# Tile 1's second chunk pair by eight plain products, one chunk's difference made on GpSimd during tile 2, and the half tile in chunk pairs

## The diff under test

The half tile is worked in chunk pairs on VectorE and ScalarE (`half_inter`, `half_quantise`, `half_silu`, `half_magnitude`), so that two chunks' 64 rows share an operation of 128 rows. `low_flags(1, 1, 1)` stands between the two pairs. The attention output of the last batch (`attn_high`, `attn_low`) is copied after tile 2. Tile 1's second chunk pair takes eight plain products of chunks 2 and 3, so it needs neither the sums of tokens nor the difference of chunk 3. That difference is made on GpSimd alone, all four parts, after the plain product that reads its place (`x3_used`), with the maximum reduction for tile 3 between them; its first user is tile 2. The flag of tile 2 is reduced on VectorE in place of GpSimd, from rows that TensorE transposes. The order of tile 1 on VectorE and ScalarE is written out (`first_tile`), with the quantisation of chunk 0 in tile 2.

```diff
@@ -559,11 +559,15 @@
             pool.wait_ge(t_step, MADE_FIRST)
             for k in range(HK):
                 more_token_sums(k)
-            pool.wait_ge(gu_ready, B)
-            for i, k in enumerate(range(T3_DVE, HK)):
-                other_sum(i, k)
-            low_parts(2, 0)
-            for n in range(3, IT + HT):
+
+            pool.wait_ge(x3_used, 1)
+            for k in range(2):
+                other_sum(k)
+            reduce_max(EARLY_FLAGS + QKV, 1 - EARLY_FLAGS % 2)
+            for k in range(2, HK):
+                other_sum(k)
+            low_parts(EARLY_FLAGS, EARLY_FLAGS % 2)
+            for n in range(EARLY_FLAGS + 1, IT + HT):
                 reduce_max(n + QKV, 1 - n % 2)
                 low_parts(n, n % 2)
 
...
@@ -669,7 +673,9 @@
                                                   start=(j == 0 and i == 0), stop=(j == TT - 1 and i == 2))
                     mm.then_inc(pv_ready, 1)
 
-            SUMS = (True, True)
+            def summed(n, p):
+                return not (isinstance(n, int) and n == 1 and p == 1)
+
             low_reg = pe.alloc_register("low_parts")
             low_reg1 = pe.alloc_register("low_parts1")
             tile_low = [pe.alloc_register(f"tile_low{i}") for i in range(2)]
...
@@ -753,7 +759,7 @@
             load_flag(0)
             for c in range(B):
                 if c >= 2:
-                    pe.wait_ge(inter_ok, c - 1)
+                    pe.wait_ge(silu_ok, c - 1)
                 half_job(ps[:, 2 + c % 2, :], c % 2, c).then_inc(gu_ready, 1)
                 if c == 1:
                     transpose_probs(B - 1)
...
@@ -806,6 +812,8 @@
                 if not isinstance(n, int):
                     pe.wait_ge(inter_ok, 2 * unit_count(n, p, 0))
                 multiply(a, weights(par, 0, 0), tokens(2 * p, 0), start=True)
+                if isinstance(n, int) and n == 2 and p == 0:
+                    low_rows(2, 0, sum_bank(0, 1))
                 if not (isinstance(n, int) and p == 0):
 
                     pe.wait_ge(part2_ok, unit_count(n, p, 0))
...
@@ -833,15 +840,15 @@
                     pe.wait_ge(part3_ok, unit_count(n, p, 0))
                 if p == 0:
                     pe.wait_ge(s_step, 4 * n)
-                if isinstance(n, int):
+                if isinstance(n, int) and summed(n, p):
                     pe.wait_ge(t_step, T1_STEPS if p else T_STEPS)
 
                 def low():
                     with pe.If_ne(tile_low[par], 0):
-                        if SUMS[p]:
+                        if summed(n, p):
...
@@ -849,22 +856,30 @@
                             add_low(b, par, (weights(par, 1, 0, True), tokens(c, 0)),
                                     (weights(par, 1, 1, True), tokens(c, 1)))
 
-                w, x = (weight_sum(par, 0), token_sum(p, 0)) if SUMS[p] else (weights(par, 1, 0), tokens(c, 0))
+                w, x = (weight_sum(par, 0), token_sum(p, 0)) if summed(n, p) else (weights(par, 1, 0), tokens(c, 0))
                 multiply(b, w, x, start=True, between=low).then_inc(part5_ready, 1)
 
             def gate_1_first(n, p, par):
 
                 pe.wait_ge(gate0_ok, unit_count(n, p, 1))
-                if SUMS[p]:
+                if summed(n, p):
                     multiply(sum_bank(par, p), weight_sum(par, 1), token_sum(p, 1))
                 else:
-                    multiply(sum_bank(par, p), weights(par, 0, 1), tokens(2 * p + 1, 1), start=True)
+                    c = 2 * p + 1
+
+                    def low():
+                        with pe.If_ne(tile_low[par], 0):
+                            add_low(sum_bank(par, p), par, (weights(par, 0, 0, True), tokens(c, 0)),
+                                    (weights(par, 0, 1, True), tokens(c, 1)))
+
+                    multiply(sum_bank(par, p), weights(par, 0, 0), tokens(c, 0), start=True,
+                             between=low).then_inc(x3_used, 1)
 
             def gate_1_second(n, p, par):
 
                 c, b = 2 * p + 1, Z_BANK
                 pe.wait_ge(part5_ok, unit_count(n, p, 1))
-                if SUMS[p]:
+                if summed(n, p):
 
                     with pe.If_ne(tile_low[par], 0):
                         multiply(b, weight_sum(par, 0), token_sum(p, 0), start=True)
...
@@ -872,21 +887,16 @@
                                 (weights(par, 0, 0, True), tokens(c, 1)), (weights(par, 0, 1, True), tokens(c, 1)))
                     mm = multiply(b, weight_sum(par, 3), tokens(c, 1))
                 else:
-                    def low():
-                        with pe.If_ne(tile_low[par], 0):
-                            add_low(b, par, (weights(par, 0, 0, True), tokens(c, 0)),
-                                    (weights(par, 0, 1, True), tokens(c, 1)))
-
-                    mm = multiply(b, weights(par, 0, 0), tokens(c, 0), start=True, between=low)
+                    mm = multiply(b, weights(par, 0, 1), tokens(c, 1), start=True)
                 mm.then_inc(part3_ready, 1)
 
             def up_1_second(n, p, par):
 
                 pe.wait_ge(gate1_ok, unit_count(n, p, 1))
-                if SUMS[p]:
+                if summed(n, p):
                     if isinstance(n, int) and n == 1 and p == 0:
                         pe.wait_ge(t3_ok, 16)
-                    elif isinstance(n, int) and n == 1:
+                    elif isinstance(n, int) and n == 2 and p == 1:
                         other_sums_made()
                     mm = multiply(sum_bank(par, p), weight_sum(par, 2), tokens(2 * p + 1, 0))
                 else:
...
@@ -1402,66 +1412,73 @@
                 quantise(job_number(n, p, 1), 1, act_q[:, par, c * CH:(c + 1) * CH])
 
 
-            for c in range(B):
-                buf, j = c % 2, c
-
-                dve.wait_ge(silu_ok, j + 1)
-                r = ROWS[c % 2]
-                nc.vector.tensor_tensor(sig0[r, buf, :], sig0[r, buf, :], mag[r, buf, :],
-                                        ALU.mult).then_inc(inter_ok, 1)
-                if c == 0:
-                    prob_t_low(B - 1)
-                if c == B - 1:
-                    gate_0(1, 0, 1)
-                quantise(j, buf, act_q[r, HALF_SLOT, c * CH:(c + 1) * CH], r)
-                if c == 2:
-                    attn_low(B - 1)
-                    low_flags(1, 1, 1)
-
-
-            dve.wait_ge(attn_lo_ok, B * DT)
-
-            def other_sum(k):
-
-                w = t3_work
-                if k > 0:
-                    dve.wait_ge(t3_step, 5 * k)
-                nc.vector.tensor_tensor(w, xn[:, 3, 0, k, :], xn[:, 3, 0, HK + k, :], ALU.subtract).then_inc(t3_step, 1)
-                dve.wait_ge(t3_step, 5 * k + 1)
-                nc.vector.tensor_tensor(w, w, xn[:, 3, 1, k, :], ALU.add).then_inc(t3_step, 1)
-                dve.wait_ge(t3_step, 5 * k + 2)
-                nc.vector.tensor_tensor(w, w, xn[:, 3, 1, HK + k, :], ALU.subtract).then_inc(t3_step, 1)
-                dve.wait_ge(t3_step, 5 * k + 3)
-                nc.vector.tensor_copy(xn[:, 3, 0, k, :], w).then_inc(t3_step, 1)
-                dve.wait_ge(t3_step, 5 * k + 4)
-                nc.vector.tensor_tensor(xn[:, 3, 1, k, :], w, xn[:, 3, 0, k, :], ALU.subtract).then_inc(t3_step, 1)
-
-            def first_half(n, par, before, prepare):
-
-                if before is None:
-
-                    dve.wait_ge(t_step, MADE_FIRST + 22 * T3_DVE)
-                    dve.wait_ge(gu_ready, B)
-                    other_sum(0)
+            def half_inter(i):
+                dve.wait_ge(silu_ok, 2 * i + 2)
+                nc.vector.tensor_tensor(sig0[:, i, :], sig0[:, i, :], mag[:, i, :], ALU.mult).then_inc(inter_ok, 2)
+
+            def half_quantise(i):
+
+                done = 2 * i + 2
+                dve.wait_ge(mag_ok, done)
+                nc.vector.tensor_scalar(rnd, mag[:, i, :], HALVES_UP, HALVES, ALU.add, ALU.max).then_inc(rnd_ok, 2)
+                dve.wait_ge(rnd_ok, done)
+                nc.vector.tensor_scalar(tmp, rnd, HALVES_DOWN, ONES, ALU.subtract, ALU.add).then_inc(floor_ok, 2)
+                dve.wait_ge(floor_ok, done)
+                dve.wait_ge(sgn_ok, done)
+                nc.vector.scalar_tensor_tensor(sgn[:, i, :], tmp, ONES_DOWN, sgn[:, i, :],
+                                               ALU.subtract, ALU.mult).then_inc(signed_ok, 2)
+                dve.wait_ge(signed_ok, done)
+                for e in range(2):
+                    c = 2 * i + e
+                    nc.vector.tensor_scalar(act_q[ROWS[e], HALF_SLOT, c * CH:(c + 1) * CH], sgn[ROWS[e], i, :],
+                                            127.0, -128.0, ALU.min, ALU.max).then_inc(q_ok, 1)
+
+            half_inter(0)
+            prob_t_low(B - 1)
+            half_quantise(0)
+            low_flags(1, 1, 1)
+            half_inter(1)
+            gate_0(1, 0, 1)
+            half_quantise(1)
+
+            def first_tile():
+
+                gate_1(1, 0, 1)
+                gu_scales(2, 0)
+                gate_0(1, 1, 1)
```

(170 more changed lines are left out.)

13 lines of the change are left out of this document (6 added, 7 removed).

## The computation

```python
# x: (4, 512, 1024); Wqkv: (1024, 768); w_gate, w_up: (2752, 1024), ternary; w_down: (1024, 2752)
xn = layernorm(x)
# attention: qkv = xn @ Wqkv + bqkv; softmax(q k^T / 16) v; @ Wo + bo
# feed-forward:
xf = xn / 128.0
gate = einsum('bsh,ih->bsi', xf, w_gate)
up = einsum('bsh,ih->bsi', xf, w_up)
inter = silu(gate) * up
inter_q = trunc(clip(inter * 128.0, -128.0, 127.0))
down = einsum('bsi,hi->bsh', inter_q, w_down)
out = trunc(clip(down * 128.0, -128.0, 127.0))
return x + attention + out
```

## Baseline

| what | value |
|---|---|
| median of three runs | 946.53 us |
| profiled execution | 945.15 us, span 943.4 us |
| TensorE matmul busy | 921.6 us (98%), 4532 matmuls |
| VectorE busy | 790.8 us (84%) |
| ScalarE busy | 580.5 us (62%) |
| GpSimd busy | 178.4 us (19%) |
| chain that ended last | TensorE 86%, VectorE 7%, DMA 3%, ScalarE 2% |

### One profiled run, no edit

How to read it: one execution, slowest core, us unless ns; L and a number is a source line. 1 busy time by engine, 2 the same in 40 slices (tenths; PEclk the granted TensorE clock), 3 DMA queues, 4 the chain that set the end, 5 groups by cost and what they waited for, 6 DMA issues and landing times.

```text
span 943.4 us, 13812 instructions
## 1 busy us (share of the span) xinstructions
PE 921.6 (98%) x4532; PEld 446.5 (47%) x4532; DVE 790.8 (84%) x1457; ACT 580.5 (62%) x852; POOL 178.4 (19%) x236
## 2 busy tenths in 40 slices
PE   7999999998999999999999999999999999999997
PEld 6566565653444444444444444444444343444443
DVE  7888596577988888888888888888888878998975
ACT  5553434646677766666666666677767555566651
POOL 0008999999000000000000000000000000000000
PEclk8999999998999999999999999999999999999999
DMA  7420200102011111111111111111123774444421
GB/s 269 164 90 1 90 0 22 46 1 90 14 66 64 65 68 67 67 67 67 67 67 67 67 67 67 67 67 67 67 87 114 321 292 157 157 156 156 156 100 45
DMA packets 18745, 87.79 MB, mean 93 GB/s; under 512 B 2320, under 2 KB 3600, under 8 KB 12688
## 3 DMA queue, kind: packets, MB, share of 16 engines
q1 hardware_dynamic: 18704, 87.24, 25.2%
HBM read 67.84 MB, written 18.35 MB: 91 GB/s over the span
## 4 chain that ended last, share of the span: by engine, by line
PE 86%; DVE 7%; DMA 3%; ACT 2%; issue 1%; SPq 0%; ACTq 0%; DVEq 0%
PE ps L789 52%; PE ps L980 12%; PE ps L941 4%; PE ps L619 2%; PE ps L623 2%; PE ps L621 2%; DMA tx<-x_feat 2%; PE ps L667 2%; PE ps L646 2%; PE ps L632 1%; PE ps L634 1%; PE ps L636 1%; PE ps L589 1%; PE ps L600 1%; PE ps L604 1%
## 5 line engine op out<-in xcount | busy, mean ns | idle before, releaser
L789 PE MATMUL ps<-xn,gu_s 128*128 128x512 f16 x672 | 158.8, 379 | 0.2 <-DVE work L1372 0.2
L789 PE MATMUL ps<-xn,gu_w 128*128 128x512 f16 x672 | 152.8, 380 | 4.7 <-DVE has_lo L1121 3.6
L789 PE MATMUL ps<-tx,gu_s 128*128 128x512 f16 x672 | 154.1, 383 | 0.1
L789 PEld LDWEIGHTS ps<-xn,gu_w 128*128 128x128 f16 x672 | 65.8, 98 | 85.1 <-DVE has_lo L1121 4.1
L789 PEld LDWEIGHTS ps<-tx,gu_s 128*128 128x128 f16 x672 | 66.2, 99 | 81.1 <-issue 2.9
L789 PEld LDWEIGHTS ps<-xn,gu_s 128*128 128x128 f16 x672 | 65.7, 98 | 79.5 <-DVE work L1372 0.7
L1360 DVE SCALAR_TENSOR_TENSOR work<-work 128x512 f16<-128x512 f32 (+1 forms) x120 | 84.7, 706 | 4.2
L789 PE MATMUL ps<-tx,gu_w 128*128 128x512 f16 x336 | 79.4, 379 | 0.7 <-DVE work L1378 0.7
L439 POOL PARTITION_ALL_REDUCE has_lo<-lo_sum x28 | 10.5, 374 | 353.7 <-ACT gu_w L1693 253.6
L1353 DVE TENSOR_SCALAR work<-work 128x512 f32<-128x512 f32 (+1 forms) x120 | 51.8, 432 | 26.7 <-ACT work L1763 26.6
L1763 ACT ACTIVATE work<-work 128x512 f32<-128x512 f32 (+1 forms) x88 | 55.0, 625 | 31.0 <-DVE work L1384 21.2
(11 more groups left out here) (225 smaller groups left out, 1763.9 us busy)
## 6 DMA issues: line engine op xcount, KB each, us to landing
gu_in<-w_gu SPq DMA_DIRECT2D x21, 1024.0 KB, 4.8
spare<-w_down SPq DMA_DIRECT2D x7, 1408.0 KB, 7.0
spill<-act_q SPq DMA_DIRECT2D x19, 512.0 KB, 2.6
xn<-spill SPq DMA_DIRECT2D x4, 2048.0 KB, 11.7
tx<-x_feat SPq DMA_DIRECT2D x8, 1024.0 KB, 5.7
gu_in<-x_tok SPq DMA_DIRECT2D x8, 512.0 KB, 3.8
gu_w<-x_tok SPq DMA_DIRECT2D x8, 512.0 KB, 6.3
out<-tx SPq DMA_DIRECT2D x16, 256.0 KB, 2.8
```

Of the source, the lines that this page charges most:

```text
L789: mm = nc.tensor.matmul(ps[:, bank, :], w[k], x[k][part], start=(start and k == 0 and part == 0), stop=(k == HK - 1 and part == 1), skip_g ...
```

## Timing with the edit

New time over old: 1.0124, so slower.

The changed kernel took 957.66 us (median; 957.09 to 958.85), against 946.15 us for the kernel before in the same comparison: a ratio of 1.0124, with a 95% interval of 1.0106 to 1.0141. It is slower by some 11.5 us.

The account below looks back on a forecast made before the run. TensorE was taken to set the time. Removing 6.9 us and adding 1.7 us of matmuls left a gain of 5.2 us, against 1 us allowed for new stalls; the forecast was 942.4 us, range 939.8 to 945.8.

Parts of the forecast that it names:

- TensorE sets the time, and the passage into tile 1 is the exception: TensorE busy 30.00 of 30 us from 300 to 330 us; entering tile 1 it stands 3.6 us for VectorE's flag reduction.
- A gain of 5.2 us there: Passage into tile 1: 3.6 us wait, some 0.5 us issue and 2.8 us clock removed; eight matmuls add 1.7 us.
- 1 us allowed for new stalls in tile 2 from GpSimd beside VectorE: Tile 2: GpSimd's differences slow VectorE, which is busy 26.72 of 30 us; 1 us of new stalls allowed.
- The maximum reduction for tile 3 splits the differences: GpSimd in tile 2: this reduction splits the differences' 20 operations, up to 27 us; no separate cost given.
- The strongest way to the other side: Tile 2: slowed VectorE or late differences stop TensorE 5 us, clock drop costs 2.8 us, giving 949 us; chance of slower 0.09.

Follow-up runs that it names:

- the tiny sum: Kernel before plus a 128x2 tensor_tensor sum on GpSimd between tile 3's maximum reduction and its flag reduction: 945.88 us, ratio 1.0004.

## Looking back

### Why the prediction was wrong

The forecast was 942.4 us, a gain (its own terms, 946.5 - 5.2 + 1, give 942.3); the kernel took 957.66 us against 946.15 us before. The main cause of the slowdown is on GpSimd: it pays for two passages between reductions over the partitions and `tensor_tensor` on the way to a flag that TensorE needs. The change puts the maximum reduction for tile 3 between the second and the third of the four parts of chunk 3's difference, and the flag reduction for tile 3 behind the fourth. GpSimd stood 7.60 us between that maximum reduction and the next `tensor_tensor`, and 6.04 us between the last `tensor_tensor` and the flag reduction. The flag therefore came at 290.2 us, and TensorE, which wanted it at 275.9 us, stood for 14.3 us and then ran at half clock, 1.2 GHz (granted clock 0.50), until about 294 us. With a copy in place of the maximum reduction alone the kernel took 946.6 us, a ratio to the kernel before of 1.0010 against 1.0124, so the first passage is worth 10.8 us. With a copy in place of the flag reduction alone the ratio was 1.0062, a saving of 5.9 us. With both the ratio was 1.0013. The savings don't add up, since the flag's passage is hidden once the first is gone.

A second loss stands behind the first: GpSimd's work slows VectorE. In the changed kernel VectorE's instructions took 787.0 us against 774.4 us in the same kernel without the differences and tile 3's two reductions, but TensorE's waits show only 1.7 us of it, since VectorE catches up while TensorE stands for the flag. With tile 3's two reductions replaced by copies the waits for VectorE are 4.5 us, and the loss takes back what the change gains, so that the kernel is only even with the one before.

**TensorE sets the time, and the passage into tile 1 is the exception: right.** The wait of 3.6 us for tile 1's flag on VectorE went, and so did the drop of the clock behind it: from 230 to 240 us TensorE began 48 matmuls, not 28. One reading in it was wrong: the flag reduction of the kernel before came behind the third quantisation of the half tile and the attention copy, not behind the fourth, which began at 234.70 us, after the flag.

**A gain of 5.2 us there (6.9 us removed, 1.7 us for eight more matmuls): right.** With the differences left out and both reductions of tile 3 by copies, TensorE took 5.4 us less than before from tile 1's first matmul to tile 3's first (47.1 against 52.6 us). The whole kernel took 939.27 us, ratio 0.9932, or 6.4 us less. That run has the extra matmuls and both transposes. The other 1 us lies outside this stretch and was not separated; tile 1's first matmul alone begins between 223.4 and 224.7 us in the traces of kernels that don't differ up to there.

**1 us allowed for new stalls in tile 2 from GpSimd beside VectorE: this is one of the two steps that failed.** With both reductions of tile 3 by copies, making the differences cost 7.7 us (ratio 1.0013 against 0.9932). TensorE's waits for VectorE are 4.5 us of it; most of the rest is slower matmuls behind those waits (a clock of 0.83 from 270 to 280 us). VectorE's instructions were the same 1440 and took 12.4 us more. Beside the differences one quantisation of VectorE took 4.8 us and without them 1.8 us. The prediction had both numbers that matter, 1019 ns against 428 ns for one operation and 26.72 busy us of 30, and then set 1 us without working it out. An estimate from its own rows: six operations slower by 0.6 us each use up the 3.3 us of slack in 30 us. The Trainium skill ("GPSIMD Engine Reference", section "Key points") says that GpSimd shares its SBUF interfaces with VectorE and contends with instructions in a two-port mode or with two SBUF inputs. These traces agree for two SBUF inputs: the `scalar_tensor_tensor` went from 0.69 to 1.53 us, and the gate sum, which has one of its inputs in PSUM, stayed at 0.68 us. The f32 `tensor_scalar` went from 0.41 to 1.38 us; whether it runs in a two-port mode no trace here shows.

**The maximum reduction for tile 3 splits the differences: seen, and priced at nothing. This is the step that made the kernel slower.** The price stood in the trace of the kernel before: after the last early reduction ended at 67.62 us, the first `tensor_tensor` began at 74.63 us, with 7.00 us of idle time put down to "issue". There nobody waited for it. In that kernel the last difference ends at 236.35 us and the next reduction starts at 254.02 us, when its data come, so the way back is hidden as well. The change adds a passage from a reduction to `tensor_tensor` that was not there, takes the slack from the passage back, and puts both onto the chain that ends at TensorE. The Trainium skill ("GPSIMD Engine Reference", section "Instruction dispatch") says that the first call to a freshly loaded kernel of GpSimd costs about 6 us with no visible instruction in the profile. The gaps of 5.79 and 6.04 us toward the reduction agree; toward `tensor_tensor` the traces show more, 6.69 to 7.60 us. That code is loaded in these gaps no run here shows directly.

**The strongest way to the other side is 949 us, by 5 us of stalls and one drop of the clock: the side was right and the size was not.** It named slowed VectorE operations and late differences. It was the flag behind the differences that stopped TensorE, not the differences, and it was late by both passages. The operations themselves were sized about right, 25.1 us in all against up to 27 us, though single ones took up to 2.02 us.

The balance, in steps of the ratio to the kernel before, taken in this order: -0.68% for the change without the differences and without tile 3's two reductions, +0.81% for the differences beside VectorE, +1.11% for the two passages of GpSimd. The sum is +1.24%, the measured ratio, as it must be for steps between runs. Where the time stands in the changed kernel is another question. It is 18.4 us slower than the run without the differences (957.66 against 939.27 us), and up to tile 3's first matmul its trace shows only 1.8 us of that (48.9 us from tile 1's first matmul, against 47.1 us). The other 16.6 us are the wait for the flag, 14.3 us, the 0.5 us behind it, and the slow clock.

### What to carry to other kernels

Before elementwise work is moved to GpSimd, list everything that it does in order, and price each passage between a reduction over the partitions and `tensor_tensor` at 6 to 7.6 us. Group the work so that those passages fall where nobody waits, or let another engine make the reduction; neither was tried here for tile 3, where the maximum reduction could have gone behind all four differences. An idle gap of GpSimd that the profile puts down to "issue" is worth pricing also where it now costs nothing: here such a gap cost 10.8 us once it came onto the critical path. And a second engine's work is not free because the engine is idle: here, with the passages gone, 20 operations on GpSimd cost 7.7 us through VectorE, which was nearly 90% busy.

### What the runs showed of the hardware

- The price of the passage hardly depends on the size of the operation: 6.77 us ahead of a sum of 128x2 elements, 6.69 to 7.60 us ahead of one of 128x512 in the eight traces; 5.79 us on the way back behind the small sum, 6.04 us behind a large one.
- A float32 copy of 128x2 elements had no such price behind a reduction (it began 0.24 us after the reduction began), behind a `tensor_tensor` (0.07 us) or ahead of one. Whether a copy followed at once by a reduction is free was not seen, since the reduction waited for its data. Why the two kinds differ was not tried.
- GpSimd's elementwise work made VectorE's slower: with 20 operations of GpSimd VectorE's 1440 instructions took 786.8 us, without them 774.4 us. Among those beside it, an f32 `tensor_scalar` of 128x512 went from 0.41 to 1.38 us, and a sum with an input in PSUM stayed at 0.68 us.
- A passage need not cost time: with the tiny sum the kernel before took 945.88 us, ratio 1.0004 (0.9994 to 1.0014), though the flag came at 278.67 us.
